# Codes of the second batch kept as 1024 + code, the second half of the high product's copy moved to VectorE, and new queue orders

### What is the reference?

```python
def fake_quant(x, scale, zp):            # scales 8/255, zero points 128
    q = clip(round(x / scale + zp), 0, 255)
    return (q - zp) * scale

# x (2, 1024, 2048), ctx (2, 2048, 2048), all float32
x = x + tanh(g_xattn) * (fake_quant(layernorm(x), s1, z1) @ fake_quant(ctx, s2, z2))

flat = layernorm(x).reshape(2048, 2048)
logits = flat @ Wr.T                                  # 4 experts, the top 2 are kept
gates = softmax(logits with all but the top 2 at -inf)
mid = einsum('tf,erf->ter', flat, A)                  # rank 16
delta = sum_e gates[e] * einsum('ter,eor->teo', mid, B) * 4
x = x + tanh(g_ffn) * delta
```

### Which lines change?

The second batch's half rows are written by ScalarE as bytes into `q2` itself, over float16 words that GpSimd has set to 1024 (`clear`). There is no `code_row` for them, and the product takes 1024 + code. What that adds to each row of the product is the sum of the row's x codes less the zero points, times 1024 + zero point and the gain; ScalarE (`sum_codes`, two passes of 1024 for each tile from 8 on) and VectorE (`shift_of_row`) form it, and `add_delta` takes it off. `slot` places the second batch's rows so that a place is empty when its row comes, and 10 staging units serve rows 32 to 63: eight in `q2`, the spare one in `q1T` and one in `c_code`. The second half of the high part's copy (`copy_hiT`) is VectorE's for every tile, and ScalarE keeps the first. The load and store queue, TensorE, VectorE, ScalarE and GpSimd all get new orders for the first nine tiles; for example x of tiles 1 and 2 and A are loaded earlier, x of tile 3 and B later.

```diff
+TWO_BASES = 9.473556003354462e+21
...
-UNITS = 17
+UNITS = 18
...
-        late_unit = (8, 9, 10, 11, 12, 13, 14, 15, 16, 13, 14, 15, 14, 15, 15, 16)
-        unit_of = [i % KT for i in range(3 * KT)] + list(late_unit)
+        late_unit = (0, 1, 2, 3, 4, 5, 6, 7, 16, 17, 0, 1, 2, 3, 4, 5, 16, 17, 0, 1, 2, 3, 16, 17, 0, 1, 16, 17, 16, 17, 16, 17)
+        unit_of = [i % KT for i in range(2 * KT)] + list(late_unit)
+
+        slot_of = (8, 9, 10, 11, 12, 13, 14, 15, 7, 6, 5, 4, 3, 2, 1, 0)
+        left_by = (25, 26, 27, 28, 29, 30, 31, 32, 40, 40, 48, 48, 54, 54, 58, 58)
+
+        def slot(batch_of, k):
+            return slot_of[k] if batch_of else k
...
+        q2_byte = q2[:, 1, :, :].rearrange("p k n -> p (k n)").bitcast(U8).rearrange("p (k n two) -> p k n two", k=KT, two=2)
+        q2_pair = q2[:, 1, :, :].rearrange("p k n -> p (k n)").bitcast(F32).rearrange("p (k n) -> p k n", k=KT)
+        code_unit = c_code[:, :, :].rearrange("p s n -> p (s n)").bitcast(F32)
...
+                elif unit_of[i] == UNITS - 2:
+                    sp.wait_ge(row_coded, 2 * KT)
...
             load_x(0, 1)
+            load_x(1, 0)
             load_row(0)
+            load_x(1, 1)
+            load_x(2, 0)
             load_row(1)
-            load_x(1, 0)
-            load_x(1, 1)
             load_row(2)
             load_row(3)
-            load_x(2, 0)
             load_x(2, 1)
             load_row(4)
             load_row(5)
+            load_row(6)
+            load_a()
+            load_row(7)
             load_x(3, 0)
+            load_row(8)
+            load_row(9)
+            load_row(10)
             load_x(3, 1)
-            for i in range(6, 16):
-                load_row(i)
-            load_a()
-            for i in range(16, 20):
-                load_row(i)
-            load_b()
-            for i in range(20, 32):
+            for i in range(11, 32):
...
+            load_row(44)
+            load_row(45)
+            store(0, 1)
+            load_row(46)
+            load_row(47)
             load_row(48)
-            store(0, 1)
             load_x(5, 0)
             load_x(5, 1)
+            store(1, 0)
+            store(1, 1)
...
+            def clear(k):
+
+                pool.wait_ge(row_scaled, left_by[k])
+                nc.gpsimd.memset(q2_pair[:, slot_of[k], :], TWO_BASES).then_inc(place_cleared, 1)
...
+                batch_of, k, h = place(i)
+                if batch_of == 0:
+                    wait(act, row_coded, i - 1)
+                    byte = c_byte[:, i % 2, :]
+                else:
+                    act.wait_ge(place_cleared, k + 1)
+                    byte = q2_byte[:, slot_of[k], half(h), 0]
+                nc.scalar.activation(byte, stage(i), ACT.Identity,
                                      bias=par[:, 3:4], scale=inv_s[:, 1:2]).then_inc(row_scaled, 1)
...
+            def sum_codes(b):
+
+                act.wait_ge(x_scaled, b + 1)
+                wait(act, row_summed, b - PER_B)
+                for h in range(2):
+                    wait(act, codes_summed, 2 * (b - PER_B) + h)
+                    nc.scalar.activation(byte_copy[:, :], x_byte[:, half(h)], ACT.Identity, bias=0.0, scale=1.0,
+                                         accum_out=code_sums[:, h:h + 1]).then_inc(codes_summed, 1)
...
-            def copy_hiT(b, h):
-                act.wait_ge(hi_turned, 2 * b + h + 1)
-                wait(act, lo_used, 2 * (b - 1) + h + 1)
-                nc.scalar.copy(hT[:, h, :, :], as16(ps_turn[h], F16).rearrange("p (k m) -> p k m", m=P)).then_inc(hiT_ready, 1)
+            def copy_hiT(b):
+                act.wait_ge(hi_turned, 2 * b + 1)
+                wait(act, lo_used, 2 * b - 1)
+                nc.scalar.copy(hT[:, 0, :, :], as16(ps_turn[0], F16).rearrange("p (k m) -> p k m", m=P)).then_inc(hiT_ready[0], 1)
...
-            for i in range(12, 30):
+            for i in range(15, 37):
                 scale_row(i)
             scale_x(4)
-            for i in range(30, 35):
-                scale_row(i)
+            scale_row(37)
+            high_part(0)
+            normal_half(0, 0)
+            copy_hiT(0)
+            normal_half(0, 1)
             copy_q1T(4)
-            high_part(0)
-            scale_row(35)
-            normal_half(0, 0)
-            copy_hiT(0, 0)
-            normal_half(0, 1)
-            copy_hiT(0, 1)
-            scale_row(36)
             copy_loT(0)
             high_part(1)
-            scale_row(37)
             normal_half(1, 0)
-            copy_hiT(1, 0)
+            normal_half(1, 1)
             gate_exp(0)
-            copy_hiT(1, 1)
-            normal_half(1, 1)
+            copy_hiT(1)
             scale_row(38)
             scale_row(39)
             copy_loT(1)
...
+            sum_codes(8)
+            scale_x(9)
             scale_row(62)
-            normal_half(6, 0)
-            copy_hiT(6, 0)
-            normal_half(6, 1)
-            copy_hiT(6, 1)
-            scale_row(63)
             copy_loT(6)
-            scale_x(9)
-            copy_q1T(9)
-            gate_exp(6)
             high_part(7)
             normal_half(7, 0)
-            copy_hiT(7, 0)
+            gate_exp(6)
+            copy_hiT(7)
+            copy_q1T(9)
             normal_half(7, 1)
-            copy_hiT(7, 1)
             copy_loT(7)
+            sum_codes(9)
+            scale_row(63)
...
-                mm = pe.matmul(product_bank(b, n)[:, :], q1T_of(b)[:, k, :], q2[:, batch(b), k, cols(n)],
+                mm = pe.matmul(product_bank(b, n)[:, :], q1T_of(b)[:, k, :], q2[:, batch(b), slot(batch(b), k), cols(n)],
...
-                        pe.wait_ge(row_coded, 2 * KT + 2 * k + n // 2 + 1)
+                        pe.wait_ge(row_scaled, 2 * KT + 2 * k + n // 2 + 1)
...
+                rows(0, 0, 0, 1, general)
                 keep_busy(7)
                 turn_q1(1, 0)
+                rows(0, 0, 1, 6, general)
+                turn_q1(2, 0)
                 keep_busy(8)
-                rows(1, 0, 0, 3, general)
-                rows(0, 0, 5, 6, general)
-                rows(1, 0, 3, 6, general)
+                rows(1, 0, 0, 6, general)
+                rows(2, 0, 0, 3, general)
...
+                main(4, 3, general, 9, 16)
+                turn_hi(3, 0)
+                turn_lo(3, 0)
                 delta(1, 0)
+                mid_hi(3, 0)
+                turn_gate(2, 5)
                 delta(1, 1)
-                mid_lo(2, 0)
-                turn_lo(2, 1)
+                turn_hi(3, 1)
+                turn_lo(3, 1)
                 delta(1, 2)
+                turn_hi(4, 0)
...
+            def shift_of_row(b):
+
+                dve.wait_ge(codes_summed, 2 * (b - PER_B) + 2)
+                nc.vector.scalar_tensor_tensor(out=row_sum[:, :], in0=code_sums[:, 0:1], scalar=code_sums[:, 1:2], in1=x_zeros[:, :],
+                                               op0=ALU.add, op1=ALU.add).then_inc(row_summed, 1)
+                dve.wait_ge(row_summed, b - PER_B + 1)
+                nc.vector.tensor_scalar(shift[:, b % RING:b % RING + 1], row_sum[:, :], code_gain[:, :], None, ALU.mult).then_inc(shift_ready, 1)
...
+            def copy_hiT(b):
+                dve.wait_ge(hi_turned, 2 * b + 2)
+                wait(dve, lo_used, 2 * b)
+                nc.vector.tensor_copy(hT[:, 1, :, :], as16(ps_turn[1], F16).rearrange("p (k m) -> p k m", m=P)).then_inc(hiT_ready[1], 1)
...
+                if b < PER_B:
+                    nc.vector.tensor_tensor(x1, src[:, :], x1, ALU.add).then_inc(out_ready, 1)
+                else:
+                    dve.wait_ge(shift_ready, b - PER_B + 1)
+                    nc.vector.scalar_tensor_tensor(out=x1, in0=src[:, :], scalar=shift[:, b % RING:b % RING + 1], in1=x1,
+                                                   op0=ALU.subtract, op1=ALU.add).then_inc(out_ready, 1)
```

More of the change, by code:

```diff
@@ L406, in _ @@
             split_a()
+            clear(0)
+            clear(1)
+            clear(2)
             power_x(4)
+            clear(3)
             power_h(0)
-            for b in range(1, 5):
+            clear(4)
+            low_part(0, 0)
+            power_h(1)
+            for b in range(2, 4):
+                low_part(b - 2, 1)
                 power_h(b)
                 low_part(b - 1, 0)
-                low_part(b - 1, 1)
+            low_part(2, 1)
+            clear(5)
+            low_part(3, 0)
+            power_h(4)
+            low_part(3, 1)
+            clear(6)
+            clear(7)
             power_x(5)
             low_part(4, 0)
+            low_part(4, 1)
+            for i in range(8, 12):
+                clear(i)
             power_x(6)
-            low_part(4, 1)
+            clear(12)
             power_h(5)
@@ L419, in _ @@
             low_part(5, 0)
+            clear(13)
+            clear(14)
+            power_x(8)
             low_part(5, 1)
-            power_x(8)
+            power_h(6)
+            low_part(6, 0)
+            low_part(6, 1)
```

(169 more changed lines are left out.)

639 lines of the change are left out of this document (281 added, 358 removed).

### What does the profiler show before the change?

How to read it: one execution, slowest core, us unless ns; L and a number is a source line. 1 busy time by engine, 2 the same in 40 slices (tenths; PEclk the granted TensorE clock), 3 DMA queues, 4 the chain that set the end, 5 groups by cost and what they waited for, 6 DMA issues and landing times. The chain is left out here.

```text
span 374.7 us, 6441 instructions
## 1 busy us (share of the span) xinstructions
PE 337.6 (90%) x2372; PEld 188.7 (50%) x2372; DVE 290.2 (77%) x715; ACT 251.0 (67%) x207; POOL 96.8 (26%) x107
## 2 busy tenths in 40 slices
PE   0579989999985789999989999999999999999984
PEld 0234434445653665455555556464656565555552
DVE  4785889589996799999947796968686877866685
ACT  1769848949999699689898147464747473756150
POOL 3100430005545322033043222140505050505000
PEclk9999999999998599999999999999999999999999
DMA  7999999960046769672570524141405020202023
GB/s 218 415 420 419 420 420 420 417 278 2 3 148 239 268 247 359 213 260 87 172 258 1 193 107 152 56 170 57 170 34 192 2 115 1 114 0 114 0 86 140
DMA packets 19185, 69.17 MB, mean 185 GB/s; under 512 B 2256, under 2 KB 2256, under 8 KB 19024
## 3 DMA queue, kind: packets, MB, share of 16 engines
q1 hardware_dynamic: 19152, 68.73, 48.4%
HBM read 51.94 MB, written 16.78 MB: 183 GB/s over the span
## 5 line engine op out<-in xcount | busy, mean ns | idle before, releaser
L671 PE MATMUL ps_main<-q,q1T 128*128 128x512 f16 x832 | 197.4, 379 | 2.2 <-ACT q1T L460 1.6
L671 PEld LDWEIGHTS ps_main<-q,q1T 128*128 128x128 f16 x832 | 77.4, 98 | 87.2 <-issue 9.0
L446 ACT ACTIVATE c_code<-q,small_tile 128x1024 uint8<-128x1024 f32 x62 | 74.7, 1239 | 25.0 <-DVE q L1139 13.7
L470 ACT ACTIVATE h_parts<-xr,small_tile 128x2048 f16<-128x2048 f32 x15 | 31.4, 2094 | 39.4 <-DVE small_tile L1217 39.4
L390 POOL TENSOR_TENSOR h_parts<-work,h_parts 128x512 f16<-128x512 f32 x30 | 34.8, 1180 | 66.3 <-ACT work L476 66.3
L1139 DVE TENSOR_SCALAR q<-c_code,small_tile 128x1024 f16<-128x1024 f16 x64 | 37.0, 580 | 14.0 <-ACT c_code L446 13.6
L1200 DVE SCALAR_TENSOR_TENSOR xr<-ps_main,small_tile,xr 128x512 f32<-128x512 f32 x52 | 38.6, 743 | 8.1 <-PE ps_main L671 8.0
L1144 DVE BATCH_NORM_STATS2 small_tile<-xr 128x6 f32<-128x512 f32 x64 | 40.9, 680 | 5.2 <-DMA xr<-in_x 5.2
L1205 DVE BATCH_NORM_STATS2 small_tile<-xr 128x6 f32<-128x512 f32 x64 | 43.6, 687 | 0.9
L1273 DVE TENSOR_TENSOR xr<-ps_delta,xr 128x512 f32<-128x512 f32 x62 | 41.2, 680 | 3.9 <-PE ps_delta L756 3.2
L381 POOL TENSOR_TENSOR small_tile<-small_tile 128x1 f32<-128x1 f32 x16 | 9.3, 583 | 128.3 <-DVE small_tile L1213 128.3
(11 more groups left out here) (122 smaller groups left out, 415.1 us busy)
## 6 DMA issues: line engine op xcount, KB each, us to landing
q<-in_ctx SPq DMA_DIRECT2D x62, 512.0 KB, 10.9
xr<-in_x SPq DMA_DIRECT2D x32, 512.0 KB, 4.9
out_x<-xr SPq DMA_DIRECT2D x30, 512.0 KB, 3.4
h_parts<-in_B SPq DMA_DIRECT2D x1, 1024.0 KB, 16.5
q1T<-in_ctx SPq DMA_DIRECT2D x2, 512.0 KB, 6.4
out_x<-xr SPq DMA_DIRECT2D x4, 256.0 KB, 2.3
xr<-in_A SPq DMA_DIRECT2D x1, 544.0 KB, 16.2
small_tile<-in_params SPq DMA_DIRECT2D x1, 3.0 KB, 2.6
```

The source lines that it names most:

```text
L446: nc.scalar.activation(c_byte[:, i % 2, :], stage(i), ACT.Identity, bias=par[:, 3:4], scale=inv_s[:, 1:2]).then_inc(row_scaled, 1)
L470: nc.scalar.activation(h_hi[:, :], xr[:, b % RING, :], ACT.Identity, bias=h_bias[:, b % 2:b % 2 + 1], scale=h_rstd[:, b % 2:b % 2 + 1]).th ...
L671: mm = pe.matmul(product_bank(b, n)[:, :], q1T_of(b)[:, k, :], q2[:, batch(b), k, cols(n)], start=(k == 0), stop=(k == KT - 1))
```

### What were the times without the change?

| | before |
|---|---|
| measured, median of 3 | 376.11 us |
| profiled execution, its own time | 376.49 us |
| span of the profiled execution | 374.7 us |
| TensorE busy (PE) | 337.6 us, 90% |
| VectorE busy (DVE) | 290.2 us, 77% |
| ScalarE busy (ACT) | 251.0 us, 67% |
| GpSimd busy (POOL) | 96.8 us, 26% |
| idle of TensorE before the keep-busy matmuls at the start | 12.2 us |
| moved by DMA | 69.17 MB, mean 185 GB/s |

### Did it help?

The kernel now needs 4.1% less time.

The changed kernel takes 360.9 us (median of 4, 360.15 to 361.15) beside 376.22 us of the kernel before on the same chip: ratio 0.9594, 95% interval 0.9569 to 0.9618, 15.3 us less. The profiled execution has a span of 359.1 us; before it was 374.7.

What follows compares the result with a forecast made beforehand. TensorE was taken to bound the kernel, busy 337.6 of 374.7 us. Gains of 7 us from gaps and clock and about 0.5 us at the end, less 1.5 us of new waits: 376.1 - 6 = 370.0 us, range 364 to 377.

Steps and rivals of the forecast that it cites:

- ScalarE and VectorE relieved between 88 and 150 us is what brings TensorE's gaps down.: Before the loop: fewer copies and rows free ScalarE by 5 plus perhaps 7 us, VectorE by about 6, shortening TensorE's waits.
- The 4.4 and 3.3 us: Between 105 and 150 us: TensorE's waits ended by VectorE's hT copy (4.4 us) and gated (3.3 us).
- some 12 us less: ScalarE, 88 to 150 us: 5 us from five fewer copies plus perhaps 7 us from rows moved earlier or later.
- At most 14 us, of which half comes back.: TensorE, 105 to 150 us: gaps of 9.4 us plus low clock of 4.5 us; half, 7 us, expected back.
- Nine or ten rows of 1247 ns: ScalarE, 88 to 150 us: of 16 code rows some six or seven stay between tile parts; perhaps 7 us saved.
- Early gaps waiting on rows and on x stay about as they are.: TensorE's early gaps, waiting on rows and on x: about unchanged.
- The low clock cost 4.5 us.: TensorE, 105 to 150 us: the low clock held about 0.4 of 10.7 us busy, 4.5 us.
- the 20 us forecast: ScalarE, mostly late: 16 sums of 1024 codes at about 1.2 us each, some 20 us.
- The 0.5 us expected from the parallel last copies: At the kernel's end: the two last copies run side by side, gaining about 0.5 us.
- The feared stall of tile 8 for lack of staged rows: Tile 8: ten staging units and two sums ahead of row 63 make it wait; about 379 us; slower overall 0.15.

### Why was the prediction wrong?

The forecast was 370.0 us, with 364 to 377 us as range; the change gave 360.9. The direction was right and the size was not: 6 us of gain were forecast and 15.3 came.

**The main cause.** The new orders of the engines' queues give most of the gain, and chiefly through the start of tile 5: with the 32 casts put back the changed kernel takes 366.5 us, 9 us less than the kernel before. Tile 5's x goes where tile 0's rows were, so its product waits for tile 0's whole low-rank chain, its store and the load. Tile 0's high part starts at 74.7 us and not at 84.9, for two reasons: its attention product is ready 7.2 us earlier by the new loads and rows of the first phase, and the other 3.0 us come from what no longer stands ahead of it in two queues, VectorE's additions of tiles 1 and 2 ahead of tile 0's bias (1.8 us) and ScalarE's copy of tile 4's codes (1.2 us of the 5.1 that ScalarE stood idle there, as the bias came late too). Tile 5 then starts 12.8 us earlier, at 123.5 us; the other 2.7 us come between tile 5's start and tile 9's first addition, where TensorE had idled for 1.4 us and now does not, and is busy for 81.9 us and not 83.2. With the old first phase in the changed kernel the high part starts 7.4 us later, tile 5 6.9 us later, and the kernel takes 368.0 us, 7.1 us more. With the new first phase alone in the old kernel the attention product is ready 7.3 us earlier, but the bias still comes only at 81.4 us and tile 4's copy ends at 82, so that the high part starts 2.9 us earlier and the kernel takes 372.7 us, 2.9 us less. The two belong together. No run took away the wait for tile 0's place itself, for instance with a sixth place in the ring; that it is this wait which ties tile 5 to tile 0 is read from the traces, where the store starts as the last delta is added and the load waits for the store.

**"ScalarE and VectorE relieved between 88 and 150 us is what brings TensorE's gaps down."** This is the step that failed. The wait of 3.8 us, the longest, did not end a chain through a full ScalarE: VectorE's copy that ended it stood behind the statistics of tile 5, and VectorE had been idle there for 3.2 us until tile 5's x was loaded. (The 4.4 and 3.3 us that the prediction took for the stretch are sums over the whole execution, 3.8 and 2.5 us of them lie between 105 and 150 us; and ScalarE was busy for 11.3 of 15 us in the middle window, so not without a break.)

Nor did the relief come in full. Between tile 0's and tile 4's high parts there are six rows and not eleven, and each tile has one copy less; but all of it runs earlier, and between 88 and 150 us ScalarE did 19 rows where it had done 16, and was busy for 55.0 us and not 58.3, where some 12 us less were forecast. And the old orders with that relief, casts left out and copies moved, take 375.7 us beside 375.5, no difference. ScalarE was busy for 15 of 15 us from 90 to 120 us, but what the end hangs on was held up less by the amount of its work than by places in the queues. The relief pays only where the orders use it: the new orders with the 32 casts put back take 366.5 us and the changed kernel 360.9, so dropping the casts for the 16 sums is worth 5.6 us there. What the copy's move is worth in the new orders was not tried.

**"At most 14 us, of which half comes back."** The bound was the idle time between 105 and 150 us and the low clock in it. It is no bound, since idle time elsewhere counts as well: between 15 and 60 us TensorE's idle fell from 6.2 to 2.8 us. Inside the stretch the size was near: by the same reckoning some 8 us came back there, 4.5 of idle time and 3.4 at the low clock (0.42 of 10.7 busy us before, 0.11 of 10.2 after), where 7 were forecast. What the sum lacked is the gain outside it. Nine or ten rows of 1247 ns, which it prices at 7 us of ScalarE, would make 11 to 12.5 if they all left the stretch.

**"Early gaps waiting on rows and on x stay about as they are."** Wrong, by 3.4 us of idle time directly and by more through tile 0's earlier end. The profile shows DMA at some 420 GB/s there before and after, so it is not the amount but the order that changed, of the loads (B's 1 MB goes behind the first batch's rows, A ahead of most of them) and of the rows that TensorE takes; the two were not tried apart.

**"The low clock cost 4.5 us."** The granted clock did average 0.58 between 120 and 135 us: most of that window ran at 1.2 GHz, not at 2.4. It fell shortly before 120 us, while TensorE idled for 3.8 us. The Trainium skill (TensorE: Matmul & The Clock Gate, Terms) puts the penalty at the time at the low level times the share of clock missing; by that rule the 13.5 us that the windows' means amount to would cost about 6.7 us, an estimate. Such a loss does not show in the time: with 25 dummy matmuls in the gaps the granted clock was 0.98 in that window, and the kernel took 376.0 us beside 375.7. Tile 5's product did start 2.1 us earlier, but its first matmuls then ran at the low clock (0.91 between 135 and 150 us) and later waits took the rest. So that run does not say what the kernel would take with no low clock at all. In the changed kernel the time at the low level between 105 and 150 us is down to some 3.3 us; the dummy run makes it likely, and does not show, that this is a sign of fewer waits more than a gain of its own.

**The costs.** The 16 sums take 16.8 us and their read-outs 3.0 us of ScalarE, as the 20 us forecast, and 16 clears 15.1 us of GpSimd. They do not show in the time: the stretch, with 14 of the 16 sums in it, from tile 9's first addition to the end takes 153.7 us, 153.8 before. The 0.5 us expected from the parallel last copies are not seen either. The feared stall of tile 8 for lack of staged rows did not come; TensorE idles for less than 0.1 us between 120 and 210 us.

**What a better reading of the page would have been.** Ask of the first instruction behind the gaps, tile 5's first product, what released it, and follow that back: codes, load, store, delta, gates, high part, and there two queues in which other tiles' work stands ahead. The Trainium skill (Perfetto Trace Analysis, Optimization Strategy) says the same in general: find the gaps of the engine that matters, the semaphore that it waits on, and make that dependency start sooner. The trace agrees, with 12.8 us of the 15.5 at tile 5's start. An idle time found on the way, as ScalarE's 5.1 us, is worth only what is left of it once the other inputs of the instruction behind it are there: 1.2 us here.

### What carries over to other kernels?

In a kernel that works through a ring of buffers, the first reuse of a place can be a date for the whole program: here what sat in the chain of the buffer's first owner, be it work or a place in a queue, moved all behind it in the kernels with the new orders (7.4 us later at its start, 7.1 us more in the end), while in the old orders 2 to 3 us at tile 5's start were lost again before tile 9. Taking work off an engine that is busy for 15 of 15 us may bring nothing (375.7 us beside 375.5) until the queues are reordered, and the new orders with all casts still in brought 9 us. When the price of a change is estimated from a window, the gaps outside it and the in-order queues ahead of the critical instruction have to be gone through as well.

### What did the runs show of the hardware that was not expected?

A cast of VectorE (128x1024 float16) takes a median of 0.48 us when no long GpSimd instruction runs beside it, and much longer when one does: 0.75 us in the middle of the 11 such casts in the kernel before, and up to 2.5 us. In the new orders with the casts put back one cast ran as long as two clears of GpSimd; VectorE's and GpSimd's timelines, in this order:

```profile
127.91 1.99 DVE L1193 TENSOR_SCALAR q<-q,small_tile 128x1024 f16<-128x1024 f16 x1
129.82 0.73 DVE L1262 SCALAR_TENSOR_TENSOR xr<-ps_main,small_tile,xr 128x512 f32<-128x512 f32 x1
```

```profile
127.78 1.84 POOL L419 MEMSET q<- 128x1024 f32 x2
```

The addition behind it is tile 5's first, 2.5 us later than in the changed kernel, where the casts are gone; 0.8 us of that is tile 5's later start. The Trainium skill (GPSIMD Engine Reference, Specifications) says that GpSimd's SBUF interfaces are shared with VectorE, with contention for instructions of VectorE in a 2-port mode or with two SBUF inputs; the 0.48 and 1.99 us agree with such a contention, though which mode the cast ran in no run here shows.

The dummy matmuls raised the granted clock from 0.58 to 0.98 in their window and changed nothing of the time (376.0 us beside 375.7), though tile 5's product started 2.1 us earlier: a higher clock in one stretch is not by itself a gain at the end.
